# The edge MLP of a graph block: 14 looped turns of six units against 21 written-out, interleaved turns of four units on parts of TensorE's array

**Trace summary.** The page is one execution under the profiler, slowest core; times in us unless marked ns, Lnnn a source line. Parts: engine busy times, 40 slices in busy tenths (PEclk is TensorE's granted clock), DMA queues, the critical chain, the costliest instruction groups (busy, mean ns, idle before and its releaser), DMA issues.

```text
span 2481.5 us, 44941 instructions
## 1 busy us (share of the span) xinstructions
PE 2241.2 (90%) x12970; PEld 1566.8 (63%) x12971; DVE 1355.8 (55%) x2922; ACT 1033.5 (42%) x2343; POOL 655.1 (26%) x782
## 2 busy tenths in 40 slices
PE   6999968888888888789999999999699999979998
PEld 5544534444554544577888888888565474548886
DVE  3223438888888888564555555555610126183444
ACT  3005633333323333226777777777331001344443
POOL 3001247777777777712000000000300000000000
PEclk9997969999999999878999999999899999989999
DMA  8604567777777766845470440004600010220000
GB/s 220 173 9 116 165 183 194 198 199 194 198 197 192 200 187 189 290 180 205 152 296 17 149 157 24 17 22 155 232 30 13 0 68 0 68 68 1 18 9 16
DMA packets 208498, 310.17 MB, mean 125 GB/s; under 512 B 55863, under 2 KB 143605, under 8 KB 203912
## 3 DMA queue, kind: packets, MB, share of 16 engines
q1 hardware_dynamic: 160806, 177.57, 22.4%
q0 software_dynamic: 39600, 125.00, 17.8%
q10 hardware_dynamic: 8034, 6.84, 0.8%
HBM read 247.10 MB, written 63.55 MB: 125 GB/s over the span
## 4 chain that ended last, share of the span: by engine, by line
PE 64%; issue 11%; DVE 9%; DMA 5%; POOL 3%; ACT 3%; another core or an unknown queue 1%; DVEq 1%; POOLq 1%; SPq 1%; ACTq 0%
PE psum L2196 12%; PE psum L2325 5%; PE psum L2240 4%; PE psum L2358 4%; PE psum L2007 4%; PE psum L2186 3%; PE psum L2187 3%; PE psum L2188 3%; PE psum L2269 3%; PE psum L2258 3%; PE psum L1944 3%; DMA xn_T<-sender_table,wide 3%; PE psum L2232 3%; POOL xn_T L938 3%; DVE big_b L1534 2%
## 5 line engine op out<-in xcount | busy, mean ns | idle before, releaser
L938 POOL DMA_INDIRECT xn_T<-sender_table,wide x372 | 380.8, 1024 | 153.5 <-issue 84.7
L2048 PE MATMUL psum<-big_b,wide 128*32 128x256 f32 (+2 forms) x3680 | 286.2, 398 | 8.9 <-POOL wide L963 8.8
L2196 PEld LDWEIGHTS psum<-xn_T,big_b 128*128 128x128 f32 x2048 | 261.9, 191 | 21.1 <-issue 3.1
L2196 PE MATMUL psum<-xn_T,big_b 128*128 128x128 f32 x2048 | 265.0, 275 | 0.0
L2048 PEld LDWEIGHTS psum<-big_b,wide 128*32 128x32 f32 x3680 | 173.5, 111 | 140.8 <-issue 66.8
L2015 PE MATMUL psum<-w_hi,h_slot 128*128 128x512 f32 x372 | 168.9, 454 | 89.2 <-DVE big_b L1535 49.1
L1130 ACT ACTIVATE wide<-psum 128x384 f32<-128x384 f32 x45 | 22.1, 490 | 425.5 <-PE psum L2059 279.1
L1708 DVE TENSOR_TENSOR w_lo<-wide,w_hi 128x512 fp32r<-128x512 f32 x184 | 127.4, 692 | 120.1 <-ACT w_hi L1221 116.1
L1533 DVE TENSOR_TENSOR big_b<-psum,xn_T 128x512 f32<-128x512 f32 x184 | 127.1, 691 | 111.9 <-DMA xn_T<-sender_table,wide 101.2
L2186 PE MATMUL psum<-w_hi,hid_hi 128*128 128x512 f32 x368 | 175.8, 478 | 12.6 <-DVE w_lo L1708 7.2
L1535 DVE TENSOR_TENSOR big_b<-xn_T,psum 128x768 f32<-128x768 f32 x184 | 174.4, 948 | 0.0
(11 more groups left out here) (392 smaller groups left out, 4143.8 us busy)
## 6 DMA issues: line engine op xcount, KB each, us to landing
big_a<-in_L_ffn_W SPq DMA_DIRECT2D x12, 2048.0 KB, 13.6
big_b<-in_L_ffn_W SPq DMA_DIRECT2D x12, 2048.0 KB, 13.6
h_slot<-edge_hidden SPq DMA_DIRECT2D x186, 128.0 KB
edge_hidden<-h_parts SPq DMA_DIRECT2D x84, 256.0 KB
wide<-in_L_ffn_W SPq DMA_DIRECT2D x8, 2048.0 KB, 23.4
tokens_sorted<-zeros SPq DMA_DIRECT2D x2, 3712.0 KB, 26.1
adj_dram<-big_a SPq DMA_DIRECT2D x1, 6400.0 KB, 28.6
xn_T<-tokens_sorted POOLq DMA_DIRECT2D x25, 256.0 KB, 2.9
```

The lines of the kernel that those rows point to most:

```text
L938: nc.gpsimd.indirect_dma_start(out=sent[q][:, j, :], out_offset=None, in_=sender_table, in_offset=bass.IndirectOffsetOnAxis(ap=indices[j], ...
L2048: nc.tensor.matmul(msg_psum[k].rearrange("p (c u) -> p c u", u=MUL)[bands[g], cols, :], hot_y[q][:, j, y, :], p[:, of, :], start=False, st ...
L2196: last = nc.tensor.matmul(psum[:, f % UP_BANKS, 0:P], ew1[a][:, c, f * P:f * P + P], tile_T[:, c, :], start=(c == 0), stop=(c == C - 1))
```

**Starting point.**

| what | value |
|---|---|
| median of 3 runs | 2488.78 us (2482.56 to 2494.38) |
| profiled execution | 2483.34 us |
| its span, first to last instruction | 2481.5 us |
| mean granted TensorE clock | 0.954 |
| busy share of the span: TensorE, VectorE, ScalarE, GpSimd | 90%, 55%, 42%, 26% |

**Computes.**

```python
h = edge_feats                                   # (41250, 8)
for W in (W_mlp1, W_mlp2, W_mlp3):               # (8, 64), (64, 64), (64, 64)
    h = SILU_2MOM * jax.nn.silu(h @ W / jnp.sqrt(jnp.float32(W.shape[0])))
tpw = h @ W_mlp4 / jnp.sqrt(jnp.float32(W_mlp4.shape[0]))   # (41250, 512)
w1, w2, w3, w4 = jnp.split(tpw, 4, axis=-1)
...
msg0 = jax.ops.segment_sum(m0, receiver, num_segments=num_nodes)
msg1 = jax.ops.segment_sum(m1, receiver, num_segments=num_nodes)
```

**Change tried.** The edge MLP is written out in 21 turns of 4 units, without a loop, and three turns are interleaved ("skewed"): each step on TensorE runs edge inputs of turn n+1, layer three of n-2, layer two of n-1 and layer one of n; each step on ScalarE runs SiLU three of n-2, SiLU two of n-1 and SiLU one of n.

Edge inputs become four plain matmuls by the identity, each into its own 32 output partitions, so that the transposed inputs of four units stand on 128 partitions by 128 columns. Layer one contracts over 64 rows (two units), with weights of 64 by 128 that are zero where the other unit stands, on the upper and on the lower half of the rows, 8 matmuls of 128 columns. Layers two and three are 4 matmuls of 512 columns with 64-by-64 weights on the four quarters of the array. A turn takes two PSUM banks, SiLU and split work on 1024 columns, and a store takes pieces of 512 numbers. `w_mlp1` moves into the region `wide`, is cleared later by POOL, just ahead of the edge loads, and is loaded with 16 DMAs by SP instead of 4. The hidden buffers move to `big_b` and `wide`.

```diff
-    PAIRS = 3
-    TURNS = -(-UNITS // (2 * PAIRS))
+    RING = 3
+    TURN_UNITS = 4
+    TURNS = -(-UNITS // TURN_UNITS)
...
+        def layer_banks(n):
+            return psum[:, n % RING * 2:n % RING * 2 + 2, :]
+        def ea_bank(n):
+            return psum[:, 6 + n % 2, 0:P]
...
# SP
-            for j in range(J):
-                sp.dma_start(w_mlp1[R * j:R * j + R, j // 2, HID * (j % 2):HID * (j % 2) + HID], A["L0_gnn_W_mlp1"])\
-                    .then_inc(loads["mlp"], 16)
...
+            sp.wait_ge(padding_ready, 4)
+            for u in range(TURN_UNITS):
+                for j in range(J):
+                    row = (u * J + j) * R
+                    sp.dma_start(w_mlp1[row:row + R, u % 2, j // 2, HID * (j % 2):HID * (j % 2) + HID], A["L0_gnn_W_mlp1"])\
+                        .then_inc(loads["mlp"], 16)
...
-            with sp.Fori(0, TURNS) as i:
-                for a in range(PAIRS):
-                    sp.wait_ge(h3_split, i * PAIRS + a + 4)
...
+            for n in range(TURNS):
+                a = n % RING
+                sp.wait_ge(h3_split, n + 1)
+                for h in range(2):
+                    sp.dma_start(hidden_cols[h, :, :, n * TURN_UNITS * P:(n + 1) * TURN_UNITS * P],
+                                 h3_parts[h * HID:(h + 1) * HID, a, :, :, :].rearrange("p q t x -> p (q t) x").bitcast(F32))\
+                        .then_inc(h3_stored[a], 16)
...
# GpSimd
+            pool.wait_ge(ea_transposed, RING)
+            nc.gpsimd.memset(w_mlp1, 0.0).then_inc(padding_ready, 1)
+            for n in range(TURNS):
+                pool.wait_ge(ea_transposed, max(RING, n + 1))
+                pool.dma_start(ea_slot[n % RING][:, :, :], edge_in.rearrange("(u p j) r -> u p (j r)", p=P, j=J)
+                               [n * TURN_UNITS:(n + 1) * TURN_UNITS, :, :].rearrange("u p k -> p u k"))\
+                    .then_inc(ea_loaded[n % RING], 16)
...
# ScalarE
-            for a in range(PAIRS):
-                act.sem_inc(silu_done[a], 3)
...
+            def silu(layer, n):
+                if not 0 <= n < TURNS:
+                    return
+                act.wait_ge(layer_done[layer], n + 1)
+                dst = h_slot[n % RING]
+                if layer == 2:
+                    dst = h3_out[n % RING]
+                    if n >= RING:
+                        act.wait_ge(h3_split, n - RING + 1)
+                scale = R ** -0.5 if layer == 0 else SILU_2MOM * HID ** -0.5
+                nc.scalar.activation(dst, layer_banks(n), ACT.Silu, scale=scale).then_inc(silu_done[layer], 1)
+            for n in range(TURNS + 2):
+                silu(2, n - 2)
+                silu(1, n - 1)
+                silu(0, n)
...
# VectorE
+            def split_hidden(n):
+                a = n % RING
+                dve.wait_ge(silu_done[2], n + 1)
+                if n >= RING:
+                    dve.wait_ge(h3_stored[a], n // RING * 32)
+                nc.vector.tensor_copy(h3_parts[:, a, :, 0, :], h3_out[a]).then_inc(hi_ready, 1)
+                dve.wait_ge(hi_ready, n + 1)
+                nc.vector.tensor_tensor(h3_parts[:, a, :, 1, :], h3_out[a], h3_parts[:, a, :, 0, :].bitcast(F32), ALU.subtract)\
...
# TensorE
+            def edge_inputs(n):
...
+                pe.wait_ge(ea_loaded[n % RING], n // RING * 16 + 16)
+                if n >= 2:
+                    pe.wait_ge(ea_T_ready, n - 1)
+                for u in range(TURN_UNITS):
+                    last = nc.tensor.matmul(ea_bank(n)[u * J * R:(u + 1) * J * R, :], ea_slot[n % RING][:, u, :], ident[:, :],
+                                            start=True, stop=True)
+                last.then_inc(ea_transposed, 1)
+            def layer_1(n):
...
+                pe.wait_ge(ea_T_ready, n + 1)
+                if n >= RING:
+                    pe.wait_ge(silu_done[2], n - RING + 1)
+                for w in range(2):
+                    for q in range(2):
+                        for k in range(2):
+                            part = slice(k * 2 * J * R, (k + 1) * 2 * J * R)
+                            last = nc.tensor.matmul(layer_banks(n)[:, k, (q * 2 + w) * P:(q * 2 + w + 1) * P], w_mlp1[part, w, q, :],
+                                                    ea_T[n % RING][part, :], start=True, stop=True)
+                last.then_inc(layer_done[0], 1)
+            def layer_2(n):
...
+                pe.wait_ge(silu_done[0], n + 1)
+                for q, h in ((0, 0), (1, 1), (1, 0), (0, 1)):
+                    rows_of, out_of = halves[h], halves[q]
+                    hidden = h_slot[n % RING].rearrange("p k (q x) -> p k q x", q=2)[rows_of, :, q, :]
+                    last = nc.tensor.matmul(layer_banks(n)[out_of, h, :].rearrange("p (k x) -> p k x", k=2),
+                                            w_mlp2[rows_of, rows_of], hidden, start=True, stop=True)
+                last.then_inc(layer_done[1], 1)
+            def layer_3(n):
...
+                pe.wait_ge(silu_done[1], n + 1)
+                for q, h in ((0, 0), (1, 1), (1, 0), (0, 1)):
+                    rows_of, out_of = halves[q], halves[h]
+                    last = nc.tensor.matmul(layer_banks(n)[out_of, q, :], w_mlp3[rows_of, rows_of], h_slot[n % RING][rows_of, h, :],
+                                            start=True, stop=True)
+                last.then_inc(layer_done[2], 1)
+            edge_inputs(0)
+            for n in range(TURNS + 2):
+                edge_inputs(n + 1)
+                layer_3(n - 2)
+                layer_2(n - 1)
+                layer_1(n)
+            pe.wait_ge(silu_done[2], TURNS)
```

More of the change, by code:

```diff
@@ L147, in sb_r @@
                 return overlay.enter_context(nc.sbuf_tensor(name, shape, F32R))
-            h3_parts = [sb_r(f"h3_parts{a}", [P, 2, 2, 2 * P]) for a in range(PAIRS)]
+            H3_OUT = RING * 2 * TURN_UNITS * P
+            sb_r("ahead_of_slots", [P, H3_OUT])
             h3_slot = [sb_r(f"h3_slot{q}", [P, 2, P]) for q in range(HALVES)]
@@ L741, in record_load @@
                              record_rows[x, record_cols(q)]).then_inc(record_loaded[q], 16)
-            for a in range(PAIRS):
-                sp.wait_ge(h3_stored[a], 32 + TURNS * 32)
+            for a in range(RING):
+                sp.wait_ge(h3_stored[a], len(range(a, TURNS, RING)) * 32)
             step = step_counter(sp, "sp_step")
@@ L921, in _ @@
             pool.wait_ge(loads["edge_in"], 16 * (1 + PAD_DMAS))
[L922 to L927, removed]
+            pool.wait_ge(ea_transposed, RING)
[5 more added lines that the diff above has]
+                    .then_inc(ea_loaded[n % RING], 16)
             pool.wait_ge(records_ready, 1)
             nc.gpsimd.memset(msg_rows[P - GRAIN:P, NT - 1, :], 0.0).then_inc(padding_ready, 1)
-            pool.wait_ge(padding_ready, 4)
+            pool.wait_ge(padding_ready, 5)
             pool.wait_ge(sender_stored, 16)
@@ L1081, in _ @@
             spread(b_row["bl"][:, :], "L1_gnn_b2", "router_bias")
-            for a in range(PAIRS):
-                act.sem_inc(silu_done[a], 3)
[L1085 to L1095, removed]
+            def silu(layer, n):
[13 more added lines that the diff above has]
+                silu(0, n)
             act.wait_ge(span_ready, 1)
-            act.wait_ge(h3_split, PAIRS * (1 + TURNS))
+            act.wait_ge(h3_split, TURNS)
             act.sem_inc(step_ready, 8)
@@ L1463, in _ @@
                 nc.vector.tensor_tensor(x_rows[:, t, :], full, x_rows[:, t, :], ALU.add).then_inc(free, 1)
-            dve.wait_ge(loads["mlp"], 16 * (J + 8))
+            dve.wait_ge(loads["mlp"], 16 * (TURN_UNITS * J + 8))
             settle(nc.vector.tensor_copy(w4_hi[:, :], w_mlp4[:, :]))
             nc.vector.tensor_tensor(w4_lo[:, :], w_mlp4[:, :], w4_hi[:, :].bitcast(F32), ALU.subtract).then_inc(w4_ready, 1)
[L1469 to L1472, removed]
@@ L1486, in _ @@
             dve.sem_inc(hot_low_ready, 8)
             dve.sem_inc(products_done, 8)
-            for a in range(PAIRS):
-                dve.sem_inc(h3_split, 1)
-                edge_inputs(a, 0, 1)
-            with dve.Fori(0, TURNS - 1) as i:
-                for a in range(PAIRS):
-                    edge_inputs(a, i + 1, i * 3 + 4)
-                for a in range(PAIRS):
-                    split_hidden(a, i, i * 3 + 6)
-            for a in range(PAIRS):
-                split_hidden(a, TURNS - 1, (TURNS - 1) * 3 + 6)
@@ L1499, in _ @@
-            dve.wait_ge(h3_split, PAIRS * (1 + TURNS))
+            edge_inputs(0)
+            for n in range(TURNS):
+                if n + 1 < TURNS:
+                    edge_inputs(n + 1)
+                if n >= 2:
+                    split_hidden(n - 2)
+            for n in range(TURNS - 2, TURNS):
+                split_hidden(n)
+            dve.wait_ge(h3_split, TURNS)
             dve.wait_ge(records_stored, 16)
@@ L1958, in _ @@
             drained(pe, ("kvT",))
-            for a in range(PAIRS):
```

(12 more changed lines are left out.)

81 lines of the change are left out of this document (31 added, 50 removed).

**Estimate beforehand.** TensorE bounds the edge MLP; afterwards a 3.28 us loop, taken as 3.5 a turn. First SiLU at 183.5, turns, cold start, last layers and gathers end at 267: 74 us saved, 71.7 after the tail, so 2417 us (range 2397 to 2447).

**Outcome.** The kernel now needs 3.2% less time.

The kernel after takes 2408.06 us, median of 8 runs (2404.84 to 2413.54), where the kernel before took 2487.56 beside it (8 runs): ratio 0.9679, 95% interval 0.9661 to 0.9698. A second set of runs gave 2414.70 (6 runs) against 2488.26: ratio 0.9698 (0.9668 to 0.9728). The forecast was 2417, the range 2397 to 2447. The profiled execution took 2411.32 us with a span of 2409.3, so against the profiled one of before the span is 72.2 us shorter (forecast 71.7).

The account below looks back on a forecast made before the run.

Parts of the forecast that it names:

- First SiLU: Start of the edge MLP: ScalarE's DMAs end about 182.1, table load 1.28, so 183.5 us.
- Pace: Edge-MLP turn: 3.5 us, the loop's 3.28 through layers two and one and a SiLU, plus 7% for clock and waiting.
- Cold start: First turns of the edge MLP: at a low clock, TensorE's 2 us double in two turns, +4 us.
- Gathers at the end of the stage: End of the edge MLP: POOL's first-sender gathers cost half of 8.5 us of waits, +4 us (bounds 0 and 8.5).
- The tail: After the last SiLU: split of 1024 columns +0.9 us, half a megabyte more in the last stores +1.5.
- Overlap: Edge-MLP matmuls on TensorE: column tiles overlap almost fully in the scatter, so full overlap was taken for quarters and row groups.
- Changes of form: TensorE's tiling changes, three a turn: no large price taken; a 0.15 us drain each would add 9.5 us over 21 turns.
- stores as the bound (1): Edge-MLP stores and edge rows take 3.75 us a turn at 297 GB/s: 6 us back, 2423; chance 0.15.
- layer one bound by weight loads (2): Layer one's 16 weight loads follow each other: 2.06 us, loop 4.3, 16 us lost, 2433; chance 0.18.
- row groups without overlap (3): In the edge MLP only column groups overlap: 6.1 us a turn on TensorE, 52 us back, 2469; chance 0.08.
- half clock (4): TensorE's clock stays at half through the edge MLP: 6.4 us a turn, 58 us back, 2475; chance 0.05.
- quarters in series (5): Array quarters run one after another in layers two and three: 10.3 us a turn, 2553 us, slower; chance 0.05.

Follow-up runs that it names:

- late-gather run: Kernel after with all twelve gathers kept but put behind the last landed store: 2408.22 us.
- run 1: Kernel after with layers two and three on the whole array again, with block-diagonal weights: 2432.66 us, ratio 0.979 to the kernel before.
- run 3: Kernel after with layer one's row groups in blocks, one after the other, instead of alternating: 2419.71 us, ratio 0.9729 to the kernel before.
- run 6: Kernel after with each turn stored as four transfers in 1-KB pieces instead of two in 2-KB pieces: 2425.94 us, ratio 0.9746 to the kernel before.
- run 7: Kernel after storing only the first 64 rows of each turn, which the edge loop reads twice: 2412.39 us, ratio 0.9665 to the kernel before.

**Why the prediction was right, and where it was not.**

The time was right, and so was most of the mechanism: packed passes run side by side, and three turns in flight hide the SiLUs. What bounds a turn was not what I had named, and several terms were off. The last SiLU was forecast to end at 267 and ended at 272.1. The total came out all the same, as 4.6 us fell behind the stage, which nothing had forecast (below). By terms:

- *First SiLU*: 185.55, not 183.5 (+2.05). I had ScalarE's DMA issues end at 182.1, as before. They start 1.1 us later (180.28 for 179.17), since the matrix products ahead of them end later, and the last one takes 1.48 us instead of 0.45.
- *Pace*: 3.325 us, not 3.5 (-3.5 over 20 turns). I expected the SiLU in the loop, 3.28, with 7% for waiting on top. The bound is TensorE's own sum: ScalarE's SiLUs hide behind it, and no 7% arose. I had that sum as 3.2.
- *Cold start*: about 1.1 less than the 4 taken. The first two steps from layer-one SiLU to layer-one SiLU take 5.12 and 4.45 us, 2.9 more than two steady turns. The late-gather run, which loses nothing at the end, agrees: its last layer-one SiLU ends 70.26 us after the first SiLU starts; 20 x 3.325 + 1.02 are 67.52, so 2.7.
- *Gathers at the end of the stage*: 11.6 in this execution (8.0 in the other), not 4: +7.6. This is the step that was mis-sized. I had seen the 8.5 us of waits in the kernel before beside its gathers, and took half with bounds 0 and 8.5. That half had no row behind it; one execution lies just under the upper bound and the other above it. Some 3 us of the 11.6 are the half speed behind the waits, which the term did not hold. Whether the denser stores make the gathers dearer than in the kernel before is not shown: with half of the stores 6.4 us stay.

267 + 2.05 - 3.5 - 1.1 + 7.6 = 272.05, measured 272.09. Two more terms meet the total:

- The last SiLU of the kernel before ended at 342.15 and not at 341.1: behind the one at 340.51, which I took for the last, comes one more, at 341.55. The stage saved 70.1 us, not 74.1.
- The tail: from the last SiLU to the first tile weights 10.8 us before, 13.2 now. Its +2.4 was exact.

So 67.6 us were saved when the edge loop's first weights start; the other 4.6 of the 72.2 fell behind that point, where nothing was changed and where runs differ by more than that. The match of 71.7 and 72.2 is partly luck.

*Overlap.* Full for the quarters (run 1) and for the row groups in the order that the change uses; for these no row of before spoke, and run 3 shows that it hangs on the order. *Changes of form*: I let the Trainium skill's rule ("TensorEngine Tiling (Array Packing)", section Key Properties) go for want of a row. The rows of after are nearer to it than I was. TensorE's timeline in the steady part (start, us, instruction):

```profile
222.43 0.61 PE L2044 MATMUL psum<-big_b,w_mlp 64*64 64x512 f32 x4
222.86 1.04 PE L2034 MATMUL psum<-big_b,w_mlp 64*64 64x512 f32 x8
223.83 1.16 PE L2023 MATMUL psum<-wide 64*128 64x128 f32 x16
224.92 0.43 PE L2009 MATMUL psum<-ident,wide 128*32 128x128 f32 x8
225.28 1.09 PE L2044 MATMUL psum<-big_b,w_mlp 64*64 64x512 f32 x8
226.18 1.04 PE L2034 MATMUL psum<-big_b,w_mlp 64*64 64x512 f32 x8
```

A round of four quarter passes takes 0.43 us (222.43 to 222.86). At that rate a turn's columns need 2 x 0.86 for layers two and three, 0.86 for layer one and 0.21 for the edge inputs, 2.79; the turn takes 3.32 (the chain cuts its pieces at ends, the timeline shows starts, so that layer three has 1.02 there and 0.90 here). The surplus is 0.04 in layer three, 0.11 in layer two, 0.23 in layer one and 0.15 in the edge inputs: it sits around the changes of form, 0.53 us a turn, 11 us in all. The estimate by the rule was 9.5. The sum survived because its passes were priced at 0.45 and 0.129, with 5% on top, which carried as much. No run changes the number of changes of form by itself, so that they are the cause is argued; the weight loads, one for each pass of layer one, could have a part in its 0.23.

The rivals: stores as the bound (1) came close, with 0.92 of the DMA engines and 6.0 us of waits, but half of the stores leave the turn at 3.33; layer one bound by weight loads (2) did not show, 1.09 us and not 2.06; row groups without overlap (3), half clock (4) and quarters in series (5) are refuted by rows and runs 1 and 3. Two of the signs that I had named failed: ScalarE is idle for 11% of the steady part, not under a tenth, and the clock is over 0.9 only there, 0.86 from 182 to 300 us.

**What to carry to other kernels.**

Packing the array and keeping several turns in flight belong together: here what was packed away reached the total only because another turn's work stood ready, and without the skew the whole change was worth nothing. Look at what runs beside a stage's end, and at what it is for: the gathers take a part of the gain back, and eight of the twelve fetch rows that nothing reads. Without these eight the kernel after took 15.5 us less in one set and the same in another, the kernel before 12.9 us less. And a span by itself doesn't tell whose gain it is: read the marks between the stages, since a loop that wasn't touched varied by 17 us between executions.

**What the hardware showed that was not expected.**

- The order of passes on two row groups decides their overlap: alternating 1.09 us, in blocks 1.64 us, for the same 16 passes of 128 columns.
- Gathers beside stores cost four turns 6 to 12 us: ScalarE waits up to 3.6 us for work that TensorE by its rows has done, and TensorE then runs at half speed for some passes. Stores alone at a DMA share of 1.01 cost nothing there, and gathers at 0.52 little.
- A store of 256 KB keeps SP for 1.08 us in the median while the queues are loaded (run 6), one of 512 KB for 1.22 us in the kernel after and for 0.60 us where only half the bytes move (run 7).
